# The end of a slot memory: sigmoids from exponentials, an early logarithm, one f32 product in place of two

## The chip, the cores and the metric

The kernel runs on 1 core of one Trainium2 chip. The metric is the time of one execution on the device in microseconds, the median of the runs shown. A profile of one execution, taken on the same core, shows every instruction of its engines: TensorE (PE, with its weight loads as PEld), VectorE (DVE), ScalarE (ACT), GpSimd (POOL) and the DMA queues (SP and ACT).

## The reference, cut to what matters

The program is one layer: an encoder, a block with state-space mixing, paged attention with 32 heads, and at the end a memory of 128 slots. The change touches this memory alone. For 1024 tokens with 512 features:

```python
query = hidden_states @ Wq.T
rq = query @ Wr.T
rk = aux_keys @ Wr.T
router_scores = jnp.einsum('bsr,nr->bsn', rq, rk) / np.sqrt(RDIM) + log_rel
top_scores, top_idx = jax.lax.top_k(router_scores, K)
attn = ... / np.sqrt(BOT) + log_rel[top_idx]      # query times the selected keys
w = jax.nn.softmax(attn, axis=-1)
aux_out = jnp.einsum('bsk,bskh->bsh', w, sel_vals)
aux_out = aux_out @ Wvd.T @ Wvu.T                  # 512 -> 32 -> 512
# uncertainty
var = jnp.var(h, axis=-1)
log_var = jnp.log1p(var)
norm_var = log_var / (jnp.mean(log_var) + 1e-06)
learned = (jax.nn.gelu(h @ Wu1.T + bu1) @ Wu2.T + bu2)[..., 0]
u = jnp.clip(norm_var * 0.5 + jax.nn.sigmoid(learned) * 2.5, 0.0, 5.0)
# gate
u_norm = jnp.clip((u - TAU_LOW) / (TAU_HIGH - TAU_LOW), 0.0, 1.0)
gate = jax.nn.sigmoid(gate_w1 * u_norm + gate_bias)
gate = jnp.where(gate < EARLY_EXIT, 0.0, gate)
return hidden_states + gate[..., None] * aux_out   # and x is added
```

## The kernel before

Each engine has one program, written out by hand in order; semaphores (`then_inc`, `wait_ge`) are the only coupling. A waiting instruction holds everything behind it on its engine. PSUM has 8 banks of 128 x 512 f32, addressed as `bank(n)`. Matmuls in f32 show in the profile as two records each, f16 ones as one.

The last stage begins when the products of the attention's output (L1958) are done. The tokens are 8 tiles of 128 or 2 halves of 512. In order, on TensorE:

- L1942 transposes the last hidden tiles; VectorE takes the statistics (L1553, L1554) and copies the transposed tile into `hT` (L1558).
- L1975 makes `rkT` from the keys, and L1977 multiplies the slot values by the downward matrix `Wvd`, in four pieces of 128 features: 128 slots x 32, which ScalarE copies to `AV` (L1099).
- L1982 makes the queries, two halves of four products each, which ScalarE copies to `queryT` (L1102); L1987 makes the router queries from them, copied to `rqT` (L1105).
- L1993 makes the router scores and L1998 the attention scores of all 128 slots. VectorE scales them (L1568, L1580), finds the eight largest (L1572, L1575), masks the others in four passes over all tiles (L1584 to L1587), takes the maximum (L1588) and negates it (L1589).
- L2003 and, after a Gelu of ScalarE (L1108), L2008 make the learned part of the uncertainty, one column per tile in bank 6.
- L2011 sums the logarithms of the variances over all partitions, by a product with a tile of ones. The logarithm (L1112) is ScalarE's, behind the Gelu.
- ScalarE and VectorE make the gate in turn: mean of the logarithms (L1592 to L1594), sigmoid (L1114), L1596 to L1600, sigmoid (L1116), threshold (L1602).
- ScalarE makes the eight exponentials of the softmax (L1119), each with its sum, VectorE the reciprocal times the gate (L1605, L1606) and scales the tiles (L1608). L2016 transposes them, L1123 copies them to `wTs`, one copy for each half.
- L2020 multiplies each half by `AV` in f32: 32 rows. ScalarE and VectorE split the result into two f16 parts (`aux16`, L1127 and L1612), as the upward matrix was split into `wvu16` (L1095, L1562) earlier in the stage. L2027 then makes the eight output tiles (4 times 128 features, 2 halves) as one f16 product each over 96 rows: high by high, high by low and low by high in one.
- VectorE adds `x2T` (L1618), to which GpSimd has added the hidden state (L744), and SP's queue stores each of the eight tiles of 256 KB (L589). The banks 4 to 7 are used in turn for the eight products.

ScalarE's functions need a table; the program that compiles the kernel puts an ACT_TABLE_LOAD ahead of a function whose table is not loaded. Copies need none of their own.

Of the kernel before, what the change touches and what calls it, by code (L numbers as in the profile page):

```python
# [14 lines left out]
F16 = mybir.dt.float16  # L15
# [7 lines left out]
P = 128  # L23
# [54 lines left out]
ROUND = 12582912.0  # L78
PI = 3.1415925
# [30 lines left out]
def encoder_attention_memory(nc, t):  # L110
    with ExitStack() as ctx:
# [3 lines left out]
        def sb(stack, name, shape, dt=F32):  # L115
            return stack.enter_context(nc.sbuf_tensor(name, shape, dt))
# [102 lines left out]
        with ExitStack() as st:  # L219
# [14 lines left out]
            AV = sb(st, "AV", [NSLOT, VB])  # L234
# [12 lines left out]
            aux16 = sb(st, "aux16", [3 * VB, TOK], F16)  # L247
            wvu16 = sb(st, "wvu16", [3 * VB, HID], F16)
# [88 lines left out]
        s_ax, s_axe, s_fo, s_fin, s_out = sem("s_ax"), sem("s_axe"), sem("s_fo"), sem("s_fin"), sem("s_out")  # L337
        s_axl = sem("s_axl")
# [409 lines left out]
        def _(act):  # L748
# [345 lines left out]
            for row in (0, VB):  # L1094
                act.activation(wvu16[row:row + VB, :], C("fwvu", VB), ACT.Copy, scale=WSCALE).then_inc(s_axe, 1)  # L1095
# [3 lines left out]
            act.activation(AV[:, :], bank(5)[:, 0:VB], ACT.Copy).then_inc(s_fe, 1)  # L1099
# [10 lines left out]
            act.wait_ge(s_bn, TILES)  # L1110

            act.activation(sm[:, 0, :], mv[:, :, 1], ACT.Ln, bias=1.0, accum_out=lsum[:, 0:1]).then_inc(s_lv, 1)  # L1112
            act.wait_ge(s_ler, 1)
            act.activation(sm[:, 1, :], bank(6)[:, 0:TILES], ACT.Sigmoid, bias=C("fbu2")).then_inc(s_sg, 1)  # L1114
            act.wait_ge(s_ga, 1)
            act.activation(sm[:, 4, :], sm[:, 3, :], ACT.Sigmoid, bias=C("fgb"), scale=C("fgw")).then_inc(s_gb, 1)  # L1116
            act.wait_ge(s_am, 1)
            for n in range(TILES):
                act.activation(asc[:, n, :], asc[:, n, :], ACT.Exp, bias=amx[:, n:n + 1],  # L1119
                               accum_out=wsum[:, n:n + 1]).then_inc(s_exw, 1)  # L1120
# [3 lines left out]
            for h in range(2):  # L1124
                act.wait_ge(s_ax, h + 1)
                for row in (0, 2 * VB):
                    act.activation(aux16[row:row + VB, HALF * h:HALF * h + HALF], bank(h)[0:VB], ACT.Copy).then_inc(s_axe, 1)  # L1127
# [3 lines left out]
        def _(dve):  # L1131
# [418 lines left out]
            for n in range(TILES + 1):  # L1550
# [4 lines left out]
                if n >= 1:  # L1555
# [5 lines left out]
            dve.wait_ge(s_axe, 2)  # L1561
            dve.scalar_tensor_tensor(out=wvu16[2 * VB:3 * VB, :], in0=C("fwvu", VB), scalar=WSCALE, in1=wvu16[0:VB, :],  # L1562
                                     op0=ALU.mult, op1=ALU.subtract).then_inc(s_axl, 1)
# [26 lines left out]

            dve.wait_ge(s_ler, 2)
            prep(dve.tensor_scalar(lsum[:, 1:2], bank(7)[:, 0:1], 1.0 / TOK, 1e-6, ALU.mult, ALU.add))  # L1592
            prep(dve.reciprocal(lsum[:, 1:2], lsum[:, 1:2]))
            prep(dve.tensor_scalar(sm[:, 2, :], sm[:, 0, :], lsum[:, 1:2], 0.5, ALU.mult, ALU.mult))  # L1594
            dve.wait_ge(s_sg, 1)
            prep(dve.scalar_tensor_tensor(out=sm[:, 3, :], in0=sm[:, 1, :], scalar=2.5, in1=sm[:, 2, :],  # L1596
# [3 lines left out]
            dve.tensor_scalar(sm[:, 3, :], sm[:, 3, :], 0.0, 1.0, ALU.max, ALU.min).then_inc(s_ga, 1)  # L1600
            dve.wait_ge(s_gb, 1)
            prep(dve.scalar_tensor_tensor(out=sm[:, 5, :], in0=sm[:, 4, :], scalar=0.05, in1=sm[:, 4, :],  # L1602
# [6 lines left out]
            for h in range(2):  # L1609
                sl = slice(HALF * h, HALF * h + HALF)  # L1610
                dve.wait_ge(s_axe, 2 * h + 4)
                dve.tensor_tensor(aux16[VB:2 * VB, sl], bank(h)[0:VB], aux16[0:VB, sl], ALU.subtract).then_inc(s_axl, 1)  # L1612
            dve.wait_ge(s_fa, 1)
            for n in range(2 * KC):
                m, h = n // 2, n % 2
                sl = slice(HALF * h, HALF * h + HALF)
                dve.wait_ge(s_fo, n + 1)
                dve.scalar_tensor_tensor(out=hT[:, m, sl], in0=bank(4 + n % 4), scalar=1 / WSCALE, in1=x2T[:, m, sl],  # L1618
                                         op0=ALU.mult, op1=ALU.add).then_inc(s_fin, 1)
# [3 lines left out]
        def _(pe):  # L1623
# [352 lines left out]
            for k in range(KC):  # L1976
                mm = pe.matmul(bank(5)[:, 0:VB], lhsT=C("fval")[:, NSLOT * k:NSLOT * k + NSLOT], rhs=C("fwvd")[:, VB * k:VB * k + VB],  # L1977
                               start=(k == 0), stop=(k == KC - 1))
            mm.then_inc(s_fp, 1)
            for h in range(2):  # L1980
# [3 lines left out]
                mm.then_inc(s_fp, 1)  # L1984
            for m in range(2):
# [3 lines left out]
            for m in range(2):  # L1989
                pe.wait_ge(s_fe, 5 + m)  # L1990
                for n in range(4):
# [8 lines left out]
                mm.then_inc(s_asp, 1)  # L2000
            for h in range(2):
# [8 lines left out]
            pe.wait_ge(s_lv, 1)  # L2010
            pe.matmul(bank(7)[:, 0:1], lhsT=ones[:, :], rhs=lsum[:, 0:1], start=True, stop=True).then_inc(s_ler, 1)  # L2011
# [6 lines left out]
            for h in range(2):  # L2018
                pe.wait_ge(s_wte, h + 1)
                pe.matmul(bank(h)[0:VB], lhsT=AV[:, :], rhs=wTs[:, HALF * h:HALF * h + HALF], start=True, stop=True).then_inc(s_ax, 1)  # L2020
            pe.wait_ge(s_axl, 3)
            pe.wait_ge(s_ga, 1)
# [104 lines left out]
```

## Time and profile before

| what | us |
|---|---|
| median of 3 runs | 1257.31 |
| lowest and highest of them | 1256.59, 1257.52 |
| the profiled execution | 1257.83 |
| its span, first to last instruction | 1256.0 |

The profile gives busy time of each engine, the chain of work that ended last (each step followed back to what released it), groups of instructions, and the timeline. A busy time of TensorE overlaps from product to product, since products are pipelined; steps of the chain do not overlap. The granted clock of TensorE is given as a share of full speed: 1.00 is 2.4 GHz and 0.50 is 1.2 GHz. Times in the rows are microseconds from the span's start.

### The profile page before, as it was taken

The page shows a single profiled execution, that of the slowest core. Times are in us where ns is not written, and L with a number is a line of the kernel's source. Part 1 is how long each engine was busy: PE and PEld are TensorE (multiplying, and loading weights), DVE is VectorE, ACT ScalarE, POOL GpSimd, SP SyncE. Part 2 cuts the span into 40 slices and gives each one's busy share as a digit, 9 for nine tenths or more (in the row PEclk, how much of TensorE's full clock was granted, in tenths as well). Part 3 has the DMA queues.
Part 4 walks back from the last instruction along what each step waited for, and adds up shares of the span by engine and source line. Part 5 has one row for each costly group of instructions (what it writes and reads, how often), then busy time and mean ns, then how long its engine had stood idle before and what let it go on. Part 6 is the DMA issues. An engine that isn't in the chain of part 4 may idle for free.

```text
span 1256.0 us, 32465 instructions
## 1 busy us (share of the span) xinstructions
PE 1186.7 (94%) x9481; PEld 763.9 (61%) x9481; DVE 853.2 (68%) x1880; ACT 743.9 (59%) x1701; POOL 658.6 (52%) x1097
## 2 busy tenths in 40 slices
PE   6989988998999998899999999999999989999995
PEld 2346554444545554688888888888888864444442
DVE  3385855646878888788888888888888865242345
ACT  2454554545567654677777787777778764232124
POOL 4220008665578856677777777777778720000020
PEclk9989989999999999899999999999999999999996
DMA  6200005579677734877777877777777779743001
GB/s 166 106 1 1 0 0 193 188 231 293 190 213 208 229 101 122 203 207 218 213 206 208 216 210 209 209 208 209 208 208 209 215 205 312 191 121 116 1 1 67
DMA packets 153164, 207.53 MB, mean 165 GB/s; under 512 B 16657, under 2 KB 107153, under 8 KB 152850
## 3 DMA queue, kind: packets, MB, share of 16 engines
q1 hardware_dynamic: 134562, 180.96, 51.9%
q10 hardware_dynamic: 18544, 25.86, 6.5%
q8 instruction: 29, 0.48, 0.2%
q14 instruction: 29, 0.24, 0.1%
HBM read 154.33 MB, written 52.43 MB: 165 GB/s over the span
## 4 chain that ended last, share of the span: by engine, by line
PE 80%; POOL 7%; issue 5%; DVE 4%; ACT 2%; DMA 2%; POOLq 1%; SPq 0%; DVEq 0%; ACTq 0%
PE psum L1878 14%; PE psum L1958 13%; PE psum L1907 13%; PE psum L1801 12%; PE psum L1892 9%; PE psum L1910 2%; PE psum L1815 2%; POOL KT L635 2%; PE psum L1890 2%; POOL ab L648 1%; POOL ab L642 1%; PE psum L1641 1%; PE psum L1633 1%; PE psum L1704 1%; PE psum L1880 1%
## 5 line engine op out<-in xcount | busy, mean ns | idle before, releaser
L1801 PE MATMUL psum<-w,x 128*128 128x512 f16 x1152 | 264.8, 382 | 1.9 <-DVE KT L1407 1.3
L1490 DVE CUSTOM_DVE_ANT_0 prob<-psum,mask,nrow 128x544 f32<-128x544 f32 x256 | 199.4, 779 | 89.7 <-PE psum L1880 87.0
L699 POOL TENSOR_SCALAR prob<-prob,ri 128x544 f32<-128x544 f32 x256 | 184.4, 720 | 108.2 <-DVE ri L1497 99.3
L1878 PE MATMUL psum<-kring,q 128*128 128x512 f16 x768 | 224.3, 383 | 5.8 <-DMA q<-q_s 3.5
L1034 ACT ACTIVATE phi<-psum 128x512 f16<-128x512 f32 (+1 forms) x256 | 166.0, 649 | 106.1 <-PE psum L1892 106.0
L1907 PE MATMUL psum<-phi,vring 128*128 128x128 f16 x2048 | 206.7, 219 | 1.7 <-DVE plo L1503 1.7
L1503 DVE TENSOR_TENSOR plo<-psum,phi 128x512 f16<-128x512 f32 (+1 forms) x256 | 193.7, 757 | 13.1 <-ACT phi L1034 4.8
L1026 ACT ACTIVATE prob<-prob,mx 128x544 f32<-128x544 f32 x256 | 191.7, 749 | 12.5 <-DVE mx L1490 5.9
L664 POOL COPY kring<-KT 128x256 f32 x512 | 188.4, 399 | 13.7 <-issue 6.0
L1801 PEld LDWEIGHTS psum<-w,x 128*128 128x128 f16 x1152 | 113.3, 99 | 124.1 <-issue 7.8
L1907 PE MATMUL psum<-plo,vring 128*128 128x128 f16 x1024 | 184.7, 219 | 0.0
L1958 PE MATMUL psum<-wo,o 128*128 128x512 f16 x768 | 168.6, 382 | 2.7 <-DVE o L1546 2.7
L1907 PEld LDWEIGHTS psum<-phi,vring 128*128 128x128 f16 x2048 | 168.1, 98 | 1.9 <-ACT phi L1034 1.9
L1892 PE MATMUL psum<-pkb,prob 128*128 128x128 f32 x1024 | 158.8, 278 | 0.7 <-POOL prob L699 0.7
L1880 PE MATMUL psum<-kring,q 128*128 128x32 f16 x768 | 137.6, 179 | 0.0
L1958 PEld LDWEIGHTS psum<-wo,o 128*128 128x128 f16 x768 | 75.5, 98 | 93.2 <-issue 5.2
L1892 PEld LDWEIGHTS psum<-pkb,prob 128*128 128x128 f32 x1024 | 114.5, 142 | 16.3 <-POOL prob L699 1.5
L1878 PEld LDWEIGHTS psum<-kring,q 128*128 128x128 f16 x768 | 75.4, 98 | 70.0 <-issue 4.3
L669 POOL TENSOR_TENSOR ab<-ab 128x512 f32<-128x512 f32 x64 | 81.1, 1268 | 59.3 <-DVE ab L1389 58.5
L744 POOL TENSOR_TENSOR x2T<-x2T,hT 128x4096 f32<-128x4096 f32 x1 | 9.3, 9319 | 182.9 <-DVE hT L1558 182.9
L1907 PEld LDWEIGHTS psum<-plo,vring 128*128 128x128 f16 x1024 | 100.2, 98 | 1.4
L1386 DVE TENSOR_TENSOR ab<-psum,tabs 128x512 f32<-128x512 f32 x80 | 55.1, 689 | 66.9 <-ACT stage L883 33.6
(284 smaller groups left out, 1899.6 us busy)
## 6 DMA issues: line engine op xcount, KB each, us to landing
vring<-vc_s SPq DMA_DIRECT2D x512, 128.0 KB, 3.1
q_s<-stage SPq DMA_DIRECT2D x16, 1024.0 KB, 5.5
o_s<-oring SPq DMA_DIRECT2D x32, 512.0 KB, 2.6
q<-q_s SPq DMA_DIRECT2D x31, 512.0 KB, 3.3
oland<-o_s SPq DMA_DIRECT2D x8, 1792.0 KB, 12.4
KT<-in_vc ACTq DMA_DIRECT2D x32, 256.0 KB, 3.3
vc_s<-KT ACTq DMA_DIRECT2D x32, 256.0 KB, 4.2
wland<-in_wqT SPq DMA_DIRECT2D x8, 1024.0 KB, 8.4
```

The costliest lines, as they stand in the source:

```text
L664: pool.tensor_copy(kring[:, par, n, :], KT[:, ds(page * (HK * S), HK * S)]).then_inc(s_kc, 1)
L699: pool.tensor_scalar(prob[:, slot, :], prob[:, slot, :], ri[:, slot:slot + 1], PSCALE, ALU.mult, ALU.mult).then_inc(s_pn, 1)
L1026: act.activation(prob[:, slot, :], prob[:, slot, :], ACT.Exp, bias=mx[:, slot:slot + 1], scale=-1.0, accum_out=rs[:, slot:slot + 1]).then_ ...
L1034: act.activation(phi[:, half, LC * u:LC * u + LC + P * u], turned(u), ACT.Copy).then_inc(s_ph, 1)
L1490: dve.tensor_tensor_reduce(out=prob[:, slot, :], in0=score(k), in1=mask[:, k // 8 % 2, :], scale=nrow[:, k // 8 % 2, group(k):group(k) + 1 ...
L1503: dve.tensor_tensor(plo[:, half, at], turned(u), phi[:, half, at], ALU.subtract).then_inc(s_pl, 1)
L1801: mm = pe.matmul(out, lhsT=lhsT, rhs=rhs, start=(k == 0 and a + b == 0), stop=(k == KC - 1 and a == 1))
L1878: pe.matmul(s[:, 0:LC].rearrange("p (a c) -> p a c", c=S), lhsT=q, rhs=kring16[:, par, 0:NPP, l, S * g:S * g + S], start=m == 0, stop=m == 2)
L1880: mm = pe.matmul(s[:, LC:LK], lhsT=q, rhs=kring16[:, par, NPP, l, S * g:S * g + S], start=m == 0, stop=m == 2)
L1892: mm = pe.transpose(bank(4 + u)[:, P * c:P * c + P], prob[:, slot, P * c:P * c + P], G("ident"))
L1907: pe.matmul(o, lhsT=vring[:, par, c, l, D * g:D * g + D], rhs=part[:, half, at], start=(c == 0 and l == 0 and part is phi), stop=False)
L1958: mm = pe.matmul(bank(m), lhsT=o16[:, par, a, r, P * m:P * m + P], rhs=wo16[:, par, b, r, :], start=first and par + r + n == 0, stop=last ...
```

## The change

- Both sigmoids are made from exponentials: ScalarE makes exp(−x), VectorE adds 1 and takes the reciprocal (`from_exponential`). The argument is kept from below −80 by a maximum (`FLOOR`), and its bias and scale are VectorE's work now. The gate's exponential stands between the fourth and the fifth of the softmax.
- The logarithm moves ahead of the queries' copies on ScalarE, its sum over the partitions between the two halves of the queries on TensorE (into a column of bank 5), and the mean's three small operations ahead of the scores on VectorE.
- L1977 is turned round and gives `AVT`, 32 x 128 slots. A new product multiplies it by the upward matrix, 128 slots x 512 (`AVW`, in bank 7, copied by ScalarE ahead of the queries).
- The eight output tiles are one f32 product each, `AVW` by `wTs`, over 128 slots. L2020, its copies, the f16 splits and `wvu16` are gone. The adds need no scale.
- 30 f16 products of 256 columns, which nothing reads, stand on TensorE between L2008 and the transposes of L2016.

```diff
@@ ScalarE
             act.wait_ge(s_pkb, 32)
-            for row in (0, VB):
-                act.activation(wvu16[row:row + VB, :], C("fwvu", VB), ACT.Copy, scale=WSCALE).then_inc(s_axe, 1)
             act.wait_ge(s_fp, 1)
             act.activation(rkT[:, :], bank(4)[0:RDIM, 0:NSLOT], ACT.Copy).then_inc(s_fe, 1)
             act.wait_ge(s_fp, 2)
-            act.activation(AV[:, :], bank(5)[:, 0:VB], ACT.Copy).then_inc(s_fe, 1)
+            act.activation(AVT[:, :], bank(5)[0:VB, 0:NSLOT], ACT.Copy).then_inc(s_fe, 1)
+            act.wait_ge(s_bn, TILES)
+            act.activation(sm[:, 0, :], mv[:, :, 1], ACT.Ln, bias=1.0, accum_out=lsum[:, 0:1]).then_inc(s_lv, 1)
+            act.wait_ge(s_aw, 1)
+            act.activation(AVW[:, :], bank(7), ACT.Copy).then_inc(s_awe, 1)
...
-            act.wait_ge(s_bn, TILES)
-
-            act.activation(sm[:, 0, :], mv[:, :, 1], ACT.Ln, bias=1.0, accum_out=lsum[:, 0:1]).then_inc(s_lv, 1)
-            act.wait_ge(s_ler, 1)
-            act.activation(sm[:, 1, :], bank(6)[:, 0:TILES], ACT.Sigmoid, bias=C("fbu2")).then_inc(s_sg, 1)
-            act.wait_ge(s_ga, 1)
-            act.activation(sm[:, 4, :], sm[:, 3, :], ACT.Sigmoid, bias=C("fgb"), scale=C("fgw")).then_inc(s_gb, 1)
+            act.wait_ge(s_ng, 2)
+            act.activation(sm[:, 1, :], sm[:, 1, :], ACT.Exp, scale=-1.0).then_inc(s_sg, 1)
             act.wait_ge(s_am, 1)
             for n in range(TILES):
+                if n == 4:
+                    act.wait_ge(s_ga, 1)
+                    act.activation(sm[:, 4, :], sm[:, 4, :], ACT.Exp, scale=-1.0).then_inc(s_gb, 1)
                 act.activation(asc[:, n, :], asc[:, n, :], ACT.Exp, bias=amx[:, n:n + 1],
                                accum_out=wsum[:, n:n + 1]).then_inc(s_exw, 1)
...
-            for h in range(2):
-                act.wait_ge(s_ax, h + 1)
-                for row in (0, 2 * VB):
-                    act.activation(aux16[row:row + VB, HALF * h:HALF * h + HALF], bank(h)[0:VB], ACT.Copy).then_inc(s_axe, 1)
@@ VectorE
-            dve.wait_ge(s_axe, 2)
-            dve.scalar_tensor_tensor(out=wvu16[2 * VB:3 * VB, :], in0=C("fwvu", VB), scalar=WSCALE, in1=wvu16[0:VB, :],
-                                     op0=ALU.mult, op1=ALU.subtract).then_inc(s_axl, 1)
+            dve.wait_ge(s_pkb, 32)
+            dve.wait_ge(s_ler, 1)
+            dve.tensor_scalar(lsum[:, 1:2], bank(5)[:, 2 * P:2 * P + 1], 1.0 / TOK, 1e-6, ALU.mult, ALU.add).then_inc(s_ng, 1)
+            dve.wait_ge(s_ng, 1)
+            prep(dve.reciprocal(lsum[:, 1:2], lsum[:, 1:2]))
+            prep(dve.tensor_scalar(sm[:, 2, :], sm[:, 0, :], lsum[:, 1:2], 0.5, ALU.mult, ALU.mult))
...
+            def from_exponential(n):
+                prep(dve.tensor_scalar(sm[:, n, :], sm[:, n, :], 1.0, None, ALU.add))
+                prep(dve.reciprocal(sm[:, n, :], sm[:, n, :]))
+
             dve.wait_ge(s_ler, 2)
-            prep(dve.tensor_scalar(lsum[:, 1:2], bank(7)[:, 0:1], 1.0 / TOK, 1e-6, ALU.mult, ALU.add))
-            prep(dve.reciprocal(lsum[:, 1:2], lsum[:, 1:2]))
-            prep(dve.tensor_scalar(sm[:, 2, :], sm[:, 0, :], lsum[:, 1:2], 0.5, ALU.mult, ALU.mult))
+            dve.tensor_scalar(sm[:, 1, :], bank(6)[:, 0:TILES], C("fbu2"), -FLOOR, ALU.add, ALU.max).then_inc(s_ng, 1)
             dve.wait_ge(s_sg, 1)
+            from_exponential(1)
...
-            dve.tensor_scalar(sm[:, 3, :], sm[:, 3, :], 0.0, 1.0, ALU.max, ALU.min).then_inc(s_ga, 1)
+            prep(dve.tensor_scalar(sm[:, 3, :], sm[:, 3, :], 0.0, 1.0, ALU.max, ALU.min))
+            prep(dve.tensor_scalar(sm[:, 4, :], sm[:, 3, :], C("fgw"), C("fgb"), ALU.mult, ALU.add))
+            dve.tensor_scalar(sm[:, 4, :], sm[:, 4, :], -FLOOR, None, ALU.max).then_inc(s_ga, 1)
             dve.wait_ge(s_gb, 1)
+            from_exponential(4)
...
-            for h in range(2):
-                sl = slice(HALF * h, HALF * h + HALF)
-                dve.wait_ge(s_axe, 2 * h + 4)
-                dve.tensor_tensor(aux16[VB:2 * VB, sl], bank(h)[0:VB], aux16[0:VB, sl], ALU.subtract).then_inc(s_axl, 1)
...
-                dve.scalar_tensor_tensor(out=hT[:, m, sl], in0=bank(4 + n % 4), scalar=1 / WSCALE, in1=x2T[:, m, sl],
-                                         op0=ALU.mult, op1=ALU.add).then_inc(s_fin, 1)
+                dve.tensor_tensor(hT[:, m, sl], bank(4 + n % 4), x2T[:, m, sl], ALU.add).then_inc(s_fin, 1)
@@ TensorE
-                mm = pe.matmul(bank(5)[:, 0:VB], lhsT=C("fval")[:, NSLOT * k:NSLOT * k + NSLOT], rhs=C("fwvd")[:, VB * k:VB * k + VB],
+                mm = pe.matmul(bank(5)[0:VB, 0:NSLOT], lhsT=C("fwvd")[:, VB * k:VB * k + VB], rhs=C("fval")[:, NSLOT * k:NSLOT * k + NSLOT],
                                start=(k == 0), stop=(k == KC - 1))
...
+                if h == 0:
+                    pe.wait_ge(s_fe, 2)
+                    pe.matmul(bank(7), lhsT=AVT[:, :], rhs=C("fwvu", VB), start=True, stop=True).then_inc(s_aw, 1)
+                    pe.wait_ge(s_lv, 1)
+                    pe.matmul(bank(5)[:, 2 * P:2 * P + 1], lhsT=ones[:, :], rhs=lsum[:, 0:1], start=True, stop=True).then_inc(s_ler, 1)
...
                 pe.wait_ge(s_fe, 5 + m)
+                pe.wait_ge(s_ng, 1)
...
+            pe.wait_ge(s_awe, 1)
...
-            pe.wait_ge(s_lv, 1)
-            pe.matmul(bank(7)[:, 0:1], lhsT=ones[:, :], rhs=lsum[:, 0:1], start=True, stop=True).then_inc(s_ler, 1)
+
+            warm = ones[:, :].bitcast(F16)
+            for _ in range(30):
+                pe.matmul(bank(2)[:, 0:2 * P], lhsT=warm[:, 0:P], rhs=warm, start=True, stop=True)
...
-            for h in range(2):
-                pe.wait_ge(s_wte, h + 1)
-                pe.matmul(bank(h)[0:VB], lhsT=AV[:, :], rhs=wTs[:, HALF * h:HALF * h + HALF], start=True, stop=True).then_inc(s_ax, 1)
-            pe.wait_ge(s_axl, 3)
-            pe.wait_ge(s_ga, 1)
             for n in range(2 * KC):
                 m, h = n // 2, n % 2
                 if n >= 4:
                     pe.wait_ge(s_fin, n - 3)
-                pe.matmul(bank(4 + n % 4), lhsT=wvu16[:, P * m:P * m + P], rhs=aux16[:, HALF * h:HALF * h + HALF],
+                pe.wait_ge(s_wte, h + 1)
+                pe.matmul(bank(4 + n % 4), lhsT=AVW[:, P * m:P * m + P], rhs=wTs[:, HALF * h:HALF * h + HALF],
                           start=True, stop=True).then_inc(s_fo, 1)
```

## Rows read from the trace of the kernel before

**Rows 1.** The profile page, part 4: the chain that ended last, by engine.

```profile
PE 80%; POOL 7%; issue 5%; DVE 4%; ACT 2%; DMA 2%; POOLq 1%; SPq 0%; DVEq 0%; ACTq 0%
```

**Rows 2.** The chain in order of time: start us, length us, engine, what.

```profile
1198.11 2.59 PE psum L1958 x12
...
1207.01 1.14 PE psum L1977 x8
...
1219.60 0.89 PE psum L1998 x8
...
1222.28 7.08 PE psum L2003 x16
...
1230.12 2.23 PE psum L2008 x16
...
1234.70 1.28 ACT L1119
...
1236.00 3.19 ACT asc L1119 x16
```

**Rows 3.** Timeline of the last stage: start us, length us, engine, line, operation, tiles.

```profile
1213.27 0.59 ACT L1102 ACTIVATE queryT<-psum 64x512 f32<-64x512 f32 x1 [4.89 <-PE psum L1982]
...
1216.60 1.91 PE L1987 MATMUL psum<-queryT,pkc 64*48 64x512 f32 x4
...
1219.16 1.28 ACT L1108 ACT_TABLE_LOAD   x1
...
1219.63 0.88 DVE L1568 SCALAR_TENSOR_TENSOR rsc<-psum,pkc 128x128 f32<-128x128 f32 x4 [12.45 <-PE psum L1993]
...
1225.94 0.69 ACT L1108 ACTIVATE uT<-psum,pkc 128x512 f32<-128x512 f32 x1 [5.51 <-PE psum L2003]
...
1230.08 1.28 ACT L1112 ACT_TABLE_LOAD   x1
...
1231.38 0.21 ACT L1112 ACTIVATE sm<-mv 128x8 f32<-128x8 f32 x1
...
1232.38 0.17 DVE L1589 TENSOR_SCALAR amx<-amx 128x8 f32<-128x8 f32 x1
...
1233.67 0.17 DVE L1598 TENSOR_SCALAR sm<-sm 128x8 f32<-128x8 f32 x1
1233.88 0.17 DVE L1599 TENSOR_SCALAR sm<-sm 128x8 f32<-128x8 f32 x1
...
1239.72 1.66 DVE L1608 TENSOR_SCALAR asc<-asc,sm 128x128 f32<-128x128 f32 x8
...
1241.22 0.60 ACT L1123 ACTIVATE wTs<-psum 128x512 f32<-128x512 f32 x1 [2.04 <-PE psum L2016]
...
1241.96 3.54 PE L2020 MATMUL psum<-wTs,AV 128*32 128x512 f32 x4
...
1248.00 4.87 DVE L1618 SCALAR_TENSOR_TENSOR hT<-psum,x2T 128x512 f32<-128x512 f32 x8 [0.56 <-PE psum L2027]
```

**Rows 4.** Stretches: length, busy us by engine (x count), TensorE's granted clock, DMA share, GB/s.

```profile
1207.50:1208.00 0.50, 0.50 (x5) 0.50 (x4) 0.00 (x0) 0.00 (x0) 0.50 (x1) 0.74 0.00 0
...
1211.00:1211.50 0.50, 0.50 (x2) 0.14 (x1) 0.00 (x0) 0.00 (x0) 0.50 (x1) 0.85 0.00 0
...
1231.50:1232.00 0.50, 0.50 (x6) 0.50 (x5) 0.50 (x1) 0.48 (x3) 0.00 (x0) 0.63 0.00 0
...
1242.04:1245.20 3.16, 3.16 (x4) 0.46 (x4) 0.06 (x1) 1.77 (x3) 0.00 (x0) 0.50 0.00 0
...
1245.00:1245.50 0.50, 0.50 (x1) 0.00 (x0) 0.35 (x1) 0.11 (x1) 0.00 (x0) 0.71 0.00 0
...
1250.50:1251.00 0.50, 0.50 (x2) 0.10 (x1) 0.50 (x2) 0.00 (x0) 0.00 (x0) 0.50 1.03 381
```

**Rows 5.** The stores of the output by tile: issues on SP's queue, and time to landing.

```profile
L589 SPq DMA_DIRECT2D out<-hT x8: 332/332/357, 1248.7 to 1252.9; - x8
...
DMA to landing us min/median/max: 2.1/2.4/2.7
```

More of the change, by code:

```diff
@@ L78 @@
 ROUND = 12582912.0
+FLOOR = 80.0
 PI = 3.1415925
@@ L233, in encoder_attention_memory @@
             rkT = sb(st, "rkT", [RDIM, NSLOT])
-            AV = sb(st, "AV", [NSLOT, VB])
+            AVT = sb(st, "AVT", [VB, NSLOT])
+            AVW = sb(st, "AVW", [NSLOT, HID])
             uT = sb(st, "uT", [P, TOK])
@@ L244, in encoder_attention_memory @@
             wTs = sb(st, "wTs", [NSLOT, TOK])
-            aux16 = sb(st, "aux16", [3 * VB, TOK], F16)
-            wvu16 = sb(st, "wvu16", [3 * VB, HID], F16)
         wolands = [htok[:, 0:REP, :], wol1[:, :, :]]
@@ L336, in encoder_attention_memory @@
         s_lv, s_sg, s_ga, s_gb = sem("s_lv"), sem("s_sg"), sem("s_ga"), sem("s_gb")
-        s_ax, s_axe, s_fo, s_fin, s_out = sem("s_ax"), sem("s_axe"), sem("s_fo"), sem("s_fin"), sem("s_out")
-        s_axl = sem("s_axl")
+        s_aw, s_awe, s_fo, s_fin, s_out = sem("s_aw"), sem("s_awe"), sem("s_fo"), sem("s_fin"), sem("s_out")
+        s_ng = sem("s_ng")
         s_seen = sem("s_seen")
```

## The prediction

> **What bounds the kernel now.** I read the shares of the whole first. TensorE carries 80% of the chain that ended last [rows 1], but nothing of that is touched: every edit lies behind the last product of the attention's output, in the last 52 us. So the question is what ends last in that stretch, and the chain in order of time answers it [rows 2]. The reader is to see four pieces in it: TensorE from 1206.6 to 1232.4 and a little over (small products, queries, scores, the uncertainty's products); from there to 1239.7 a ping-pong of small VectorE and ScalarE instructions, in which TensorE does nothing and a table load of 1.28 us stands; transposes, products and copies in turn until 1248.0; and adds and stores to 1256.0. Then I read the timeline for what runs beside the chain [rows 3], the stretches with TensorE's clock [rows 4], and the stores [rows 5].
>
> **A. The front of the stretch, to 1232.5: about 0.95 us later.**
> The small product is turned round: its 8 passes now move 128 columns where they moved 32. They took 1.14 us. Eight passes of 128 columns take 0.89 in the scores [rows 2]. So −0.2, and 0 at worst, since a weight load of 32 columns replaces one of 128.
> Between the two halves of the queries TensorE gets a product of 512 moving columns in f32, two passes. Sixteen such passes take 7.08 us, 0.44 each [rows 2]: +0.88. Then comes the column of ones, +0.28: two passes of one column, each half of what a pair of the 16 passes of L2008 costs (2.23/16 = 0.14 each) [rows 2], up to 0.5 at a low clock. Sum: −0.2 + 0.88 + 0.28 = +0.95, between 0.9 and 1.4.
> Waits that this adds: TensorE waits for the logarithm ahead of the second half of the queries. The logarithm follows the copy of the small product, which ended at 1207.01 + 1.14 = 1208.15 [rows 2]: 0.3, then a load of 1.28, 0.21 for the logarithm and as much for its sum [rows 3], so about 1210.2. TensorE comes there at some 1213.9 (it ended the first half just ahead of the copy at 1213.27; −0.2, +0.88), 3.7 us later. ScalarE waits for the slot-value product ahead of the first query copy, which moves from 1213.27 to about 1214.6 and ends at 1215.2. Its reader, L1987, starts only when both halves are done, 1216.6 before and 1217.5 now [rows 3], so 2.3 us cover it. VectorE's wait for the mean and its three small operations fall in the 12.45 us in which it idles ahead of L1568 [rows 3]. If any of these covers were gone it would cost the wait itself, once. The removed f16 copies on ScalarE and VectorE lay in idle time too and give nothing.
> VectorE's work from the router scores to the negated maximum is unbroken after that idle time, so it ends 0.95 later as well: at 1232.55 + 0.95 = 1233.5 (L1589 started at 1232.38 and took 0.17). TensorE's L2008 ends at 1232.35 + 0.95 = 1233.3. Both ends of the fork come together, and the mean of the logarithm, which stood behind them, is gone.
>
> **B. From the maximum to the first scaled tile: 7.17 us become 4.5, −2.65.**
> Before: 1232.55 to 1239.72. After: one VectorE operation (0.2) and one exponential (0.21 as L1112 [rows 3], up to 0.40 as one of a whole tile, 3.19/8), 0.45 with the hand-overs. Then ScalarE goes on without a break: the eight exponentials with their read-outs take 3.19 [rows 2], and the gate's exponential is put between the fourth and the fifth, +0.3. VectorE meanwhile runs eight small operations at the 0.21 us from L1598 to L1599, 1.7 us, against four tiles of exponentials, 1.6 us: a tie, at most 0.2 lost. The way from the last exponential to the first scaled tile stays 0.53 (1239.19 to 1239.72). Sum: 0.45 + 3.19 + 0.3 + 0.53 = 4.5. The table load of the exponentials is no longer behind a sigmoid but behind the second Gelu, some 1231.1 to 1232.4, ahead of its wait. That loads start ahead of the wait shows in L1108: load at 1219.16, input only at 1225.9 [rows 3]. If it is not so, 1.28 come back.
> The rows show what a load costs: the activation of L1112 starts 1.30 us after its load began [rows 3]. The Trainium skill (ScalarE: Activation LUTs, What ACT_TABLE_LOAD costs) adds a drain of about 1.38 us to each switch. By that section the sum would gain another 1.4 us; the trace shows 0.02 us between load and activation, and the measurement decides.
>
> **C. From the first scaled tile to the last add: 13.16 us become about 9.85, −3.3.**
> Before: 1239.72 to 1252.88 (adds from 1248.00 for 4.87 us). The copy of the first half started 1.50 after the first scaled tile and the next product 2.24 after it [rows 3]. There TensorE's clock was at 0.50 [rows 4], 1.2 GHz. At 2.4 GHz the transposes keep up with VectorE, which needs 0.2 a tile: I take −0.2, so 2.04. Then all eight products follow at once. Each is f32, 128 rows deep, 512 columns, two passes: 2 × 0.44 = 0.885 at the full clock [rows 2], 7.08 for eight. The second half's copy follows the first's by half of VectorE's eight tiles, 1.66/2 = 0.83 [rows 3], within the first product. The adds, 0.6 each, are faster than the products, so only the last one is behind them: 0.73. Sum: 2.04 + 7.08 + 0.73 = 9.85. Gone are the four low-clock passes of L2020 (3.54), the four copies behind them and the two subtractions.
> All hangs on the clock. At the low clock a pass is 0.88 (3.54 for four, L2020 [rows 3]), so eight products are 14.2 us, and part C loses 3.8 instead of gaining 3.3. The 30 unread products are there for it. They are f16 with 256 columns; twelve f16 products of 512 columns take 2.59 [rows 2], so 30 of half the size take 3.2 us at the full clock and 6.5 at the low. They start at 1233.3, when L2008 is done, and end between 1236.5 and 1239.8; the transposes are due at 1238.2. Where the clock falls in between they take about 4.8 to 5.5 and just fit; entirely at the low clock they push the end by up to 1.3. The rows show the clock following what TensorE did (the moment of a change is worked out from the mean of the half microsecond in which it falls): it fell at 1207.75 after the sparse work from 1204 on and rose at 1211.15 in the unbroken queries; it fell at 1231.65 in L2008 and rose at 1245.25 after four unbroken passes [rows 4]. Unbroken products up to the transposes and then unbroken f32 products should keep it up. The Trainium skill (TensorE: Matmul & The Clock Gate, What's actually happening) says that the low clock is the default and activity releases it. Its remark that the changes are not tied to the kernel's start makes my second case possible in any run: the clock falls across the gap around the transposes.
>
> **D. The tail: −0.4.** The last add ended at 1252.88 and the span at 1256.0, 3.1. A store of 256 KB lands in 2.4 in the middle, 2.1 to 2.7 in all [rows 5]: the adds came faster than the transfers went. At 0.885 a tile the queue is nearly empty, so 2.7. Bounds 0 and −0.6.
>
> **Sum.** 0.95 − 2.65 − 3.3 − 0.4 = −5.4: span 1250.6, profiled run 1252.4 (it lay 1.83 over its span). Its time of 1257.83 was 0.5 over the median of 1257.31, so the median after is 1251.9; I say 1252.0. From the bounds: A +0.45 later, B +0.3, unread products +1.3, D +0.4 on one side; on the other a clock that never falls, B −0.1 and D −0.2.
>
> **Rivals.**
> 1. The clock drops once inside the eight products. A low stretch lasted 3.4 us (1207.75 to 1211.15) [rows 4] and costs half of it, 1.7: 1253.7. For it: transposes come at half density with 0.7 us of nothing behind. Against: the unread products end right ahead.
> 2. A hidden load or a hand-over turns up on the path (the exponentials' load behind the wait, 1.28, or VectorE's eight operations holding up the fifth exponential): 1253.3.
> 3. Slower: the unread products do not raise the clock and the eight products run at 1.2 GHz throughout. Part C is then +3.8 instead of −3.3: 1252.0 + 7.1 + 0.2 for the transposes = 1259.3. It decides from 10.8 us of low clock on (5.4 gained, half of the low time lost). Against: four passes alone raised it at 1245.25. That the work at the end is bound by the stores, so that nothing of C comes through, is excluded: eight stores of 256 KB are 5.5 us at the 381 GB/s seen [rows 4], under 7.08.
>
> **How the numbers follow.** Forecast 0.66, rival 1 0.16, rival 2 0.10, rival 3 0.03, another loss that takes all but 2.5 us 0.05. The likeliest's own range is 1251.0 to 1253.0; to hold 8 in 10 it must take in rival 1: 1250.8 to 1254.0. What a measurement of this kernel can tell from no change is 0.2%, 2.5 us, so faster is under 1254.8: forecast, rivals 1 and 2 and a little, 0.93; same 0.04; slower 0.03.
>
> **What would show it.** In the profile after: no sigmoid and three loads in the last stage, none of them between the maximum and the exponentials; L2008's successor products unbroken from about 1233.3; first scaled tile near 1238.0; eight f32 products about 0.885 apart at clock 1.00; last store issued near 1247.9. Wrong would be: passes 0.88 apart at the end, a wait of ScalarE for VectorE over 0.3 us ahead of the fifth exponential, or a TensorE wait ahead of the second half of the queries.

## The result, and the profile after

| | before | after |
|---|---|---|
| median, us | 1256.95 (4 runs, 1255.36 to 1257.52) | 1249.36 (4 runs, 1248.93 to 1249.48) |
| span of the profiled execution | 1256.0 | 1247.5 |

The ratio is 0.9941, with a 95% interval of 0.9924 to 0.9958: 7.6 us faster. Forecast were 1252.0 and a range from 1250.8 to 1254.0, so the direction was right, the gain was larger than forecast, and the time lies 1.4 us below the range. Of all runs reported here one, an execution of before_again, stood in a slower state (1395.1 us at a mean granted clock of 0.834) and is left out of every comparison.

First the shares. The page of the changed kernel, part 4, answers to [rows 1]: TensorE has the same share of the chain.

```profile
PE 80%; POOL 6%; DVE 5%; issue 4%; ACT 2%; DMA 2%; POOLq 1%; ACTq 0%; SPq 0%; DVEq 0%
```

Then the chain of the changed kernel in order of time (start, length, engine, what), the counterpart of [rows 2]. Its line numbers differ from those of the kernel before: L1978 is the small product turned round, L1983 are the queries, L1988 is the new product and L1990 the column of ones; L1567 scales the first router scores and L1587 takes the maximum; L2011 and L2016 are the uncertainty's products, L2021 the unread ones, L2026 the transposes, L2033 the last products and L1620 the adds.

```profile
1202.02 0.61 ACT htok L1091
...
1205.27 0.99 PE psum L1978 x8
1206.26 3.58 PE psum L1983 x8
1209.83 1.05 PE psum L1988 x2
1210.88 0.31 PE psum L1990 x2
1211.20 3.58 PE psum L1983 x8
...
1217.81 0.88 DVE rsc L1567 x4
...
1229.31 1.23 DVE amx L1587
...
1233.14 1.55 ACT asc L1119 x8
...
1235.21 0.30 DVE asc L1614
1235.56 1.70 PE psum L2026 x8
1237.26 7.06 PE psum L2033 x16
1244.34 0.69 DVE hT L1620
```

From 1217.8 to 1230.7 the chain now runs through VectorE, where [rows 2] had TensorE's products. The two products that the change adds (L1988, L1990) stand ahead of it with 1.36 us. At the end 16 passes follow each other in 7.06 us, and only one add stands behind them.

The timeline of the changed kernel shows the gate (columns as in [rows 3]): the load of the exponentials' table begins behind the second Gelu and is over 1.4 us before its first use, and the two exponentials that replace the sigmoids take 0.21 each.

```profile
1228.19 1.28 ACT L1113 ACT_TABLE_LOAD   x1
...
1230.03 5.10 PE L2021 MATMUL psum<-ones 128*128 128x256 f16 x30
1230.56 0.17 DVE L1588 TENSOR_SCALAR amx<-amx 128x8 f32<-128x8 f32 x1
1230.64 0.22 DVE L1596 TENSOR_SCALAR sm<-psum,pkc 128x8 f32<-128x8 f32 x1
1230.89 0.21 ACT L1113 ACTIVATE sm<-sm 128x8 f32<-128x8 f32 x1 [1.42 <-DVE sm L1596]
...
1232.93 0.21 ACT L1118 ACTIVATE sm<-sm 128x8 f32<-128x8 f32 x1 [0.29 <-DVE sm L1605]
...
1244.34 0.69 DVE L1620 TENSOR_TENSOR hT<-psum,x2T 128x512 f32<-128x512 f32 x1 [0.17 <-PE psum L2033]
```

The stretches (columns as in [rows 4]) show the clock: from the entry into the stage to the last add it fell once, at the end of L2016 (at 0.62 between 1230.0 and 1230.5), rose while the unread products ran, and was full under the last ones. In the queries, where it fell at 1207.75 before, it did not fall. The view of the stores answers to [rows 5]: all land in 2.0 to 2.1 us.

```profile
1207.50:1208.00 0.50, 0.50 (x3) 0.18 (x2) 0.00 (x0) 0.49 (x3) 0.50 (x1) 1.00 0.00 0
...
1230.00:1230.50 0.50, 0.50 (x5) 0.42 (x5) 0.50 (x1) 0.00 (x0) 0.00 (x0) 0.62 0.00 0
1233.50:1234.00 0.50, 0.50 (x7) 0.40 (x5) 0.24 (x2) 0.50 (x4) 0.00 (x0) 0.97 0.00 0
1237.00:1244.00 7.00, 7.00 (x18) 3.02 (x17) 4.67 (x7) 0.71 (x2) 0.00 (x0) 1.00 0.50 186
```

```profile
DMA to landing us min/median/max: 2.0/2.0/2.1
```

### The profile page after: what moved, and what is told of

Same layout as the page of the kernel before. It is cut to its first block, busy times and chain, and to the rows that moved or that the text cites. A ratio compares the mean times of both kernels' runs of the same rounds, so it can differ in the third digit from the quotient of the medians.

```text
span 1247.5 us, 32542 instructions
## 1 busy us (share of the span) xinstructions
PE 1187.9 (95%) x9517; PEld 766.4 (61%) x9517; DVE 855.0 (69%) x1884; ACT 739.4 (59%) x1695; POOL 658.1 (53%) x1097
## 4 chain that ended last, share of the span: by engine, by line
PE 80%; POOL 6%; DVE 5%; issue 4%; ACT 2%; DMA 2%; POOLq 1%; ACTq 0%; SPq 0%; DVEq 0%
PE psum L1879 14%; PE psum L1959 13%; PE psum L1908 13%; PE psum L1802 11%; PE psum L1893 9%; PE psum L1911 2%; PE psum L1816 2%; PE psum L1891 2%; PE psum L1634 2%; PE psum L1642 2%; POOL KT L635 1%; POOL ab L648 1%; PE psum L1705 1%; PE psum L1881 1%; POOL x L632 1%
```

## The experiments

Every profile is cut at the same moments: the start of the last copy of the hidden state (L1091, called the entry here; the instructions ahead of it are the same), the first router score on VectorE, the end of the negated maximum, the first scaled tile, the end of the last add, and the end of the span. The stage is all from the entry to the end of the span. A to D are the parts of the prediction; all in us. In the rows of a run the line numbers are those of its own kernel.

| profile | entry | A: to the scores | to the maximum | B: to the scaled tile | C: to the last add | D: to the end | stage |
|---|---|---|---|---|---|---|---|
| before | 1203.76 | 15.87 | 12.92 | 7.17 | 13.15 | 3.10 | 52.24 |
| before_again | 1200.22 | 17.55 | 12.92 | 7.05 | 12.70 | 3.10 | 53.28 |
| before_third | 1202.61 | 15.86 | 12.93 | 7.37 | 12.94 | 3.09 | 52.19 |
| after | 1202.02 | 15.79 | 12.92 | 4.48 | 9.82 | 2.46 | 45.48 |
| after_again | 1197.55 | 17.43 | 12.91 | 4.48 | 9.81 | 2.46 | 47.05 |
| after_third | 1197.73 | 17.44 | 12.92 | 4.49 | 9.81 | 2.47 | 47.13 |
| no_unread | 1201.99 | 17.44 | 12.91 | 4.48 | 12.13 | 2.47 | 49.41 |
| gate_alone | 1200.52 | 16.39 | 12.92 | 4.48 | 12.84 | 3.09 | 49.68 |
| products_only | 1201.50 | 17.12 | 12.92 | 6.99 | 11.08 | 2.46 | 50.60 |
| front_unread | 1196.96 | 15.79 | 12.92 | 4.49 | 9.81 | 3.98 | 46.94 |
| late_slots | 1197.00 | 14.29 | 12.92 | 4.40 | 9.80 | 2.48 | 43.90 |
| late_front | 1202.47 | 14.29 | 12.92 | 4.39 | 9.81 | 2.46 | 43.87 |
| late_split | 1201.82 | 14.28 | 12.93 | 4.39 | 8.46 | 2.83 | 42.89 |
| split_front | 1200.54 | 14.28 | 12.92 | 4.39 | 8.46 | 2.82 | 42.87 |

**before_again, after_again, before_third, after_third.** No edit: the two kernels again.

> The kernel before once more, for a second profile. Theory 1 (TensorE's clock falls and rises at moments of its own, which lie otherwise against the kernel in each execution): the start of the last copy of the hidden state, 1203.76 in the first profile, is off by 1 us or more, and the clock's fall in the queries (1207.75 to 1211.15) lies elsewhere or is absent; the last stage, 52.2 us from that copy to the end, then comes out by 1 to 1.7 us shorter. Theory 2 (the edit itself holds the clock and starts the stage earlier): the same moments within 0.3 us and the fall in the queries again.

> The changed kernel once more. Theory 1: the start of the last copy of the hidden state, 1202.02 in its first profile, moves by 0.5 us or more, and in some profile the clock falls in the queries, with 1.4 us more in the last stage (45.5 in its first profile). Theory 2: 1202.0 and 45.5 again within 0.3 us, clock full from 1202 to 1230.

> The kernel before a third time. If the time ahead of the edited stage varies by itself: the last copy of the hidden state starts anywhere between 1197 and 1204, and the stage takes 52 to 53.5. If the edit had moved it (through places in memory, say): 1200 or later, where the changed kernel and its variants start it at 1197 to 1202.

> The changed kernel a third time. From the maximum to the first scaled tile 4.5, to the last add 9.8, to the end 2.5, whatever the clock does; to the first router score 15.8 with the full clock in the queries and 17.4 with a fall. The last copy of the hidden state anywhere between 1197 and 1204.

Measured: medians 1254.78 and 1253.43 of the kernel before under its new names, 1247.80 and 1249.84 of the changed one (ratios 0.9937, 0.9919 to 0.9954, and 0.9961, 0.9947 to 0.9975). The entry of the kernel before lay at 1203.76, 1200.22 and 1202.61, that of the changed one at 1202.02, 1197.55 and 1197.73. So theory 2, the same moments within 0.3 us, is refuted. Theory 1 holds in part. The entry moves, and the fall in the queries came in the second profile of the changed kernel, with 1.57 us more. But in before_again the fall neither left the place nor made the stage shorter: the stage was 1.04 us longer where 1 to 1.7 shorter had been forecast.

In the second profile of the changed kernel the small product took 1.58 us where the first had 1.06, and half of the queries 4.77 where it had 3.65 (timeline, TensorE):

```profile
1200.72 1.58 PE L1978 MATMUL psum<-pkc 128*32 128x128 f32 x8
1202.23 4.77 PE L1983 MATMUL psum<-hT,pkc 128*64 128x512 f32 x8
...
1208.29 3.65 PE L1983 MATMUL psum<-hT,pkc 128*64 128x512 f32 x8
```

and the stretches of that profile show where the clock falls and where it rises. The fall is 3.6 us after the entry, against 4.0 in the first profile of before (1207.74 and 1203.76):

```profile
1201.00:1201.50 0.50, 0.50 (x6) 0.43 (x4) 0.00 (x0) 0.16 (x1) 0.50 (x1) 0.61 0.00 0
...
1204.50:1205.00 0.50, 0.50 (x2) 0.14 (x1) 0.00 (x0) 0.00 (x0) 0.50 (x1) 0.97 0.00 0
```

In before_again the same low stretch lasts from 1203.7 to 1210.5, twice as long as in the other profiles, though TensorE's queries are unbroken from 1205.0 on. That is why its part A is 17.55:

```profile
1203.50:1204.00 0.50, 0.50 (x4) 0.50 (x5) 0.14 (x1) 0.27 (x1) 0.50 (x1) 0.70 0.00 0
...
1210.50:1211.00 0.50, 0.50 (x2) 0.14 (x1) 0.00 (x0) 0.00 (x0) 0.50 (x1) 0.98 0.00 0
```

Over all 14 profiles this fall, where there is one, comes 3.5 to 4.0 us after the entry, while the small product runs. What varies is whether it comes, and in one case how long it lasts.

Whether the edit also moves the entry is not settled. The entry of before_third, 1202.61, was allowed by both of its theories. All four profiles with the old products (gate_alone too) have it at 1200.2 or later, those with the new ones between 1197.0 and 1202.5. In time, the kernel before was run 81 more times in three groups (1250.8 to 1261.4, mean 1255.3), and the changed kernel's 18 further times have a mean of 1248.6 (1244.1 to 1251.1). The difference is 6.7 us, but 8.0 and 5.5 in the two groups taken by themselves. The stage alone gives 52.6 − 46.6 = 6.0 from three profiles of each, which among themselves differ by 1.1 and 1.7. The 0.7 us between the two differences is within the error, so a share of the part ahead is neither shown nor excluded.

**no_unread.** The changed kernel without this:

```diff
-            warm = ones[:, :].bitcast(F16)
-            for _ in range(30):
-                pe.matmul(bank(2)[:, 0:2 * P], lhsT=warm[:, 0:P], rhs=warm, start=True, stop=True)
```

> The changed kernel without the 30 unread products. If they hold the clock up: the transposes and the first of the eight last products run at 0.50, passes 0.85 us apart for up to 3.4 us or more, so 1.7 to 4 us slower than the changed kernel (1251 to 1253.5). Rival, the unread products only fill: no difference, the last products 0.43 a pass from the first on.

Measured: median 1252.26, ratio 0.9972 (0.9949 to 0.9994), and part C 12.13 instead of 9.81. The timeline (TensorE) and the stretches show it: transposes and the first of the last products at 0.50, the rise only at 1243.3.

```profile
1237.16 1.97 PE L2023 MATMUL psum<-pkb,asc 128*128 128x128 f32 x8 [5.38 <-DVE asc L1614]
1238.97 9.26 PE L2030 MATMUL psum<-wTs,AVW 128*128 128x512 f32 x16
```

```profile
1233.00:1233.50 0.50, 0.00 (x0) 0.00 (x0) 0.43 (x3) 0.50 (x5) 0.00 (x0) 0.53 0.00 0
1237.00:1242.50 5.50, 5.34 (x12) 2.98 (x13) 2.18 (x9) 1.19 (x2) 0.00 (x0) 0.50 0.00 0
1243.00:1243.50 0.50, 0.50 (x2) 0.16 (x1) 0.48 (x1) 0.00 (x0) 0.00 (x0) 0.72 0.85 315
```

The unread products are worth 2.3 us in this stage, by one profile of no_unread. Without them the change still gains, but its part C is then only 0.6 to 1.0 us shorter than in the kernel before (12.70 to 13.15): most of what C gains is the clock. The same unread products in the kernel before were not tried, so how much of C they would give there, without the new product, is open.

**gate_alone.** (A first form, gate_only, did not build and gave no result.) On the kernel before, only the gate and the logarithm; the column of ones goes between the halves of the queries:

```diff
+                if h == 0:
+                    pe.wait_ge(s_lv, 1)
+                    pe.wait_ge(s_fe, 2)
+                    pe.matmul(bank(5)[:, 2 * P:2 * P + 1], lhsT=ones[:, :], rhs=lsum[:, 0:1], start=True, stop=True).then_inc(s_ler, 1)
...
+                if n == 4:
+                    act.wait_ge(s_ga, 1)
+                    act.activation(sm[:, 4, :], sm[:, 4, :], ACT.Exp, scale=-1.0).then_inc(s_gb, 1)
```

> The kernel before with the gate and the logarithm changed, the slot values and the last products as before, no unread products. From the last copy of the hidden state to the end, by the terms of the prediction: 52.2 to 53.3 of before, -2.65 for part B, about 0 for the column of ones that moves (0.3 in, 0.44 out), so 49.6 to 50.7. If the sum over all parts hides that B gave nothing: over 51.5.

Measured: stage 49.68, at the lower end of the forecast, part B 4.48 against 7.05 to 7.37, median 1252.54. In the ratio this is not told from no change (0.9986, 0.9964 to 1.0009): the times spread by some 10 us, while the profile tells parts of it to 0.1.

**products_only.** The changed kernel with the sigmoids, the late logarithm and its column behind L2008, as before:

```diff
+            act.wait_ge(s_ler, 1)
+            act.activation(sm[:, 1, :], bank(6)[:, 0:TILES], ACT.Sigmoid, bias=C("fbu2")).then_inc(s_sg, 1)
+            act.wait_ge(s_ga, 1)
+            act.activation(sm[:, 4, :], sm[:, 3, :], ACT.Sigmoid, bias=C("fgb"), scale=C("fgw")).then_inc(s_gb, 1)
```

> The changed kernel with the gate and the logarithm of the kernel before, with the new slot-value product, the f32 last products and the 30 unread ones. By the terms: +0.7 for the product at the front, -3.3 and -0.5 for parts C and D, so 49.1 to 50.2 from the last copy of the hidden state. Rival, the unread products end 1.7 us earlier against the transposes than in the changed kernel and the clock falls among the last products: 1.7 more, 50.8 to 51.9.

Measured: stage 50.60, median 1252.82, ratio 0.9986 (0.9964 to 1.0009). The rival's mechanism came: C is 11.08, and the stage lies between the forecast and the rival's range, 0.2 us from the latter. The timeline (TensorE) shows the unread products done at 1234.5, an idle time of 4.37 us, and last products of 8.32 us; the stretch shows the fall.

```profile
1231.07 3.43 PE L2008 MATMUL psum<-ones 128*128 128x256 f16 x30
1238.87 1.90 PE L2013 MATMUL psum<-pkb,asc 128*128 128x128 f32 x8 [4.37 <-DVE asc L1602]
...
1240.56 8.32 PE L2020 MATMUL psum<-wTs,AVW 128*128 128x512 f32 x16
```

```profile
1239.50:1240.00 0.50, 0.50 (x4) 0.43 (x3) 0.50 (x4) 0.09 (x1) 0.00 (x0) 0.57 0.00 0
1242.50:1243.00 0.50, 0.50 (x2) 0.26 (x1) 0.26 (x1) 0.00 (x0) 0.00 (x0) 0.52 0.00 0
```

So 30 is a number for the short way of the new gate: with 7.8 us to fill (1231.07 to 1238.87), the same 30 end too early. The two halves of the change lean on each other.

**front_unread.** 14 unread products in TensorE's wait for the last copies of `hT`:

```diff
+            pe.wait_ge(s_hT, TILES - 3)
+            front = ones[:, :].bitcast(F16)
+            for _ in range(14):
+                pe.matmul(bank(4)[:, 0:2 * P], lhsT=front[:, 0:P], rhs=front, start=True, stop=True)
             pe.wait_ge(s_pkb, 32)
```

> The changed kernel with 14 more unread products in TensorE's 1.6 us of waiting ahead of the router keys. If the fall of the clock in the queries is due to this gap, it is gone whatever the moments of the clock: 45.5 from the last copy of the hidden state in every execution, where the changed kernel had 45.5 and 47.05, so 0.5 to 1 us faster in the median. Rival, the gap is not its cause: the fall appears still, at 47.

Measured: median 1248.89, ratio 0.9958 (0.9941 to 0.9976). The clock was full from 1197 to 1212 and A was 15.79. The stage is 46.94 because its last store took 3.5 us to land where all others of the changed kernels took about 2: the only such case. That its median would be 0.5 to 1 us lower than the changed kernel's is not shown (1249.36, 1247.80 and 1249.84 there). Over all profiles: with these 14 products (front_unread, late_front, split_front) there was no fall in any of 3; without them there was one in 8 of 11, and none in after, late_slots and late_split. That fits, but three profiles don't settle it, since the clock stays full without them too. All four profiles with the old products had the fall, and four of the seven with the new ones and without the 14, so whether the change itself makes it rarer is open as well.

**late_slots, late_front.** The product with the upward matrix and the column of ones move behind L2011 (L2003 before), `AVW`'s copy behind the second Gelu, the mean's three operations behind the maximum, and the gate's exponential ahead of the sixth of the softmax; late_front adds the 14 products above.

```diff
-                if h == 0:
-                    pe.wait_ge(s_fe, 2)
-                    pe.matmul(bank(7), lhsT=AVT[:, :], rhs=C("fwvu", VB), start=True, stop=True).then_inc(s_aw, 1)
...
+            pe.matmul(bank(3), lhsT=AVT[:, :], rhs=C("fwvu", VB), start=True, stop=True).then_inc(s_aw, 1)
+            pe.wait_ge(s_lv, 1)
+            pe.wait_ge(s_rse, 4)
+            pe.matmul(bank(4)[:, 0:1], lhsT=ones[:, :], rhs=lsum[:, 0:1], start=True, stop=True).then_inc(s_ler, 1)
             pe.wait_ge(s_fe, 8)
```

> The changed kernel with the product of slot values and upward matrix and the column of ones put behind the uncertainty's products, where TensorE waits for a Gelu, and the gate's exponential ahead of the sixth. In the changed kernel VectorE's unbroken work from the router scores to the maximum ends last, and the two products stand ahead of it with 1.36 us. If that is so: 1.0 to 1.4 us less from the last copy of the hidden state, 44.1 to 45.9. If TensorE's chain to the uncertainty bound it: no gain or 0.5 us more.

> The kernel with the late slot product and 14 unread products more in TensorE's wait ahead of the router keys. If that wait is what makes the clock fall in the queries: 14.3 us from the last copy of the hidden state to the first router score, 43.9 to the end, whatever the moments of the clock. Rival: the fall appears all the same, 1.6 more.

Measured: stages 43.90 and 43.87. That is 1.6 less than the first profile of the changed kernel, whose clock was full in the queries too, where 1.0 to 1.4 were forecast: 1.50 of it in A and 0.08 in B. The medians, 1249.77 (ratio 0.9954, 0.9940 to 0.9968) and 1248.20 (0.9943, 0.9925 to 0.9961), do not tell them from the changed kernel. A is 14.29 where the changed kernel with the same full clock has 15.79. The timeline of late_slots (L2005 is the moved product, L2008 the column of ones, L2011 the uncertainty's second product) shows the moved product beside the Gelu that TensorE waits for. L2011 now starts 0.5 us behind the Gelu's end, but still ends, at 1224.1, just ahead of the maximum at 1224.2:

```profile
1220.86 1.12 PE L2005 MATMUL psum<-pkc,AVT 32*128 32x512 f32 x2
1220.96 0.69 ACT L1108 ACTIVATE uT<-psum,pkc 128x512 f32<-128x512 f32 x1 [2.75 <-PE psum L2002]
1221.91 0.38 PE L2008 MATMUL psum<-lsum,ones 128*128 128x1 f32 x2
...
1222.15 1.93 PE L2011 MATMUL psum<-pkc,uT 128*128 128x1 f32 x16
```

**late_split, split_front.** `AVW` and `wTs` as f16 high and low parts (the low ones by subtractions on VectorE), three f16 products for each output tile; the late product as in late_slots; split_front adds the 14 products.

```diff
-                pe.matmul(bank(4 + n % 4), lhsT=AVW[:, P * m:P * m + P], rhs=wTs[:, HALF * h:HALF * h + HALF],
-                          start=True, stop=True).then_inc(s_fo, 1)
...
+                pe.matmul(bank(4 + n % 4), lhsT=AVW[:, 0, P * m:P * m + P], rhs=wTs[:, 0, sl], start=True, stop=False)
+                pe.matmul(bank(4 + n % 4), lhsT=AVW[:, 1, P * m:P * m + P], rhs=wTs[:, 0, sl], start=False, stop=False)
+                pe.wait_ge(s_ng, h + 3)
+                pe.matmul(bank(4 + n % 4), lhsT=AVW[:, 0, P * m:P * m + P], rhs=wTs[:, 1, sl],
+                          start=False, stop=True).then_inc(s_fo, 1)
```

> The kernel with the late slot product, and the last products made of three f16 products each, high and low parts of both factors, instead of one in f32. Three f16 products of 512 columns are 0.65 us (2.59 for twelve), the f32 one took 0.86: eight give 5.2 instead of 6.9; VectorE's low part of the first half costs 0.7 ahead of the third product, of which the two first hide 0.43. From the first scaled tile to the last add 9.8 becomes 8.3 to 8.6, and 42.4 to 43.0 from the last copy of the hidden state. If the stores then bound it (eight are 5.5 us at 381 GB/s), the tail after the last add grows from 2.5 to 3.1 and 0.6 of the gain is lost.

> All that helped together: the late slot product, the last products in three f16 ones, and 14 unread products in TensorE's wait ahead of the router keys. If the terms add: 14.3 + 12.9 + 4.4 + 8.5 + 2.8 = 42.9 from the last copy of the hidden state, as with late_split alone, since there the clock happened not to fall in the queries; in the times, where late_split has the fall in some executions and this has it in none, some 0.8 us less on the mean, 3.6 less than the changed kernel (1245). Rival: the part ahead of the stage spreads by more than that and the times show no difference to the changed kernel that can be told.

Measured: stages 42.89 and 42.87, as forecast, medians 1248.77 (ratio 0.9956, 0.9939 to 0.9974) and 1246.56 (0.9911, 0.9887 to 0.9935). C fell by 1.35 against the changed kernel, and D grew by 0.37 as the adds now come faster than the stores. The chain of split_front shows two new bounds: the unread products run up to the transposes, and VectorE's adds, not the products, set the pace at the end.

```profile
1227.61 4.96 PE psum L2026 x30
1232.58 1.61 PE psum L2033 x8
...
1234.84 0.42 DVE wTs L1618
1235.26 0.19 issue
1235.45 5.14 DVE hT L1624 x8
```

Its stage is 3.7 us shorter than the mean of the changed kernel's three, and 2.6 shorter than the one of them with a full clock in the queries. Its times (1245 was forecast) stand beside a kernel before with a median of 1259.4, about 4 us above that of the other groups, so how far it beats the changed kernel in time is not measured. Fewer unread products for this shorter way were not tried.

## Why the prediction was right or wrong

**Two steps failed: the base on which the sum stood, and A, the front of the stretch (+0.95).** The first pair of profiles differs by 8.5 us of span where 5.4 were forecast. The missing 3.1 are, by the table of the profiles, 1.74 in the entry, which the sum put at no change, 1.03 in A (−0.08 instead of +0.95), 0.24 in D, and 0.04 and 0.03 in B and C.

A was mis-sized in two ways that hid each other. At an equal clock it costs more than forecast. Late_slots shows the front without the two products, 14.29, and with them it is 15.79: +1.50, of which 1.05 and 0.31 are in the chain, where 0.88 and 0.28 were forecast, and the rest is in resuming the queries. The profiles with one low stretch of 3.4 us in the front say the same: 15.87 and 15.86 before, 17.43 and 17.44 after, +1.57. The −0.2 for the small product turned round is not there. It compared 1.14 us, within which the clock fell (1207.74), with passes at the full clock. The earlier the clock fell, the longer the old form took (timeline of before, before_third and before_again; the fall is 0.8, 0.6 and 0.3 us behind its start), and in the trace the passes of both forms start 0.11 us apart at the full clock:

```profile
1206.94 1.21 PE L1977 MATMUL psum<-pkc 128*128 128x32 f32 x8
```

```profile
1205.78 1.43 PE L1977 MATMUL psum<-pkc 128*128 128x32 f32 x8
```

```profile
1203.39 1.67 PE L1977 MATMUL psum<-pkc 128*128 128x32 f32 x8
```

So the term was too small by about 0.6. And A was worked out as if the fall of the clock at 1207.75 belonged to the kernel. In the changed kernel the front took 15.79 without the fall and 17.43 with it, 1.64 more. In the first pair the kernel before had the fall and the changed one had not: +1.5 and −1.6 gave −0.08. That A came out near nothing there is luck of the clock.

The base was the other half. The prediction treated the 1203.76 us ahead of the stage as fixed and three runs within 1 us as the whole spread. The six profiles of the two kernels have the entry at 1197.6 to 1203.8, and the kernel before ran from 1250.8 to 1261.4 when timed 81 times. The three runs that stood as base, median 1257.31, lay 2.0 above the mean of those 81: the forecast gain of 5.3 taken from 1255.3 gives 1250.0, which is below the stated range too. The stage alone gained 6.0 on the mean of three profiles each, against 5.4 forecast. What moves the entry was not found. The Trainium skill (TensorE: Matmul & The Clock Gate, What's actually happening) says that the gate's timing does not restart with a kernel. The trace agrees in part: under the same code the fall in the front came in two profiles of the changed kernel and not in the third, and in the kernel before it lasted 3.4, 6.8 and 3.4 us; but where it came, it came within the same half microsecond of the work (3.5 to 4.0 us after the entry, eight times). The prediction used that sentence only for a fall inside the eight products, where it bears on the front as well. The three medians of the changed kernel, 1249.36, 1247.80 and 1249.84, lie around 1249; a range as wide as this spread would have held them.

**B, −2.65, was right**: 4.48 to 4.49 in the three profiles of the changed kernel against 4.5 forecast, and 7.05 to 7.37 before. ScalarE waited 0.29 for VectorE ahead of the fifth exponential, just under the bound that the prediction had named. With the gate's exponential ahead of the sixth it is 4.40, so the tie cost 0.1. One load left the path, and its 1.28 is within the 2.7 gained. With the drain that the Trainium skill (ScalarE: Activation LUTs, What ACT_TABLE_LOAD costs) adds, B would have gained 4.1; it did not in any of the profiles.

**C, −3.3, was right** in size (9.82 against 9.85), with its condition: the unread products must end close to the transposes. Rival 1, one fall under the last products for 1.7, did not come in the changed kernel but did in products_only (11.08, 1.3 more), where 4.4 us of idle time lay ahead of the transposes. Most of this gain is the unread products' (2.3 of 3.3), as the prediction said of the clock. Rival 3 needed a clock that stays low through all eight products, 7.1 us. Without unread products it rose at 1243.3, after 4.3 us of unbroken f32 passes, and that cost 2.3. In before_again it rose only after 5.5 us of unbroken passes, the longest wait of the 14 profiles, so 2.3 is not the worst that can come. But under unbroken work no low stretch came near the 10.8 us from which rival 3 would have turned the sign.

**D, −0.4, was −0.64**: with the adds 0.86 apart each store found the queue empty and landed in 2.0, where the prediction had kept 2.4 to 2.7.

**The covers held.** The logarithm was ready at 1208.2 and TensorE came for it at 1210.8; the first query copy moved to 1211.4 and its reader started at 1214.7. Rival 2, a load on the path, did not come.

## What to carry to other kernels

A clock fall that one profile shows in an unchanged stretch is no constant of the kernel: price each edit at an equal clock, check that both rows of a comparison stand at the same clock from start to end, and put the fall into the range on both sides. Measure a stage of 50 us by its own moments in several profiles, since the time of the 1250 us kernel spread by 10.6 us and the stage by 1.1 to 1.7. Unread products pay when they reach up to the next dense work; how many that takes depends on the length of the wait, and an edit that shortens or lengthens it needs the number set anew.

## What the runs showed of the hardware

The f32 products of 512 columns came 0.86 to 0.88 us apart at 2.4 GHz (16 passes in 7.06 us), four times an f16 one (2.59 for twelve). Three f16 products (0.65) in place of one f32 took 1.35 us off part C. Two f32 passes over 32 rows took 1.05 us in the chain of the changed kernel, no less than the 0.88 of two passes over 128 rows in an unbroken run. Eight f32 passes of 32 columns under a weight of 128 and eight of 128 columns under a weight of 32 started 0.11 us apart alike at the full clock (L1977 of before, L1978 of after). In 8 of the 11 profiles without unread products ahead of it the clock fell while the small product ran, 3.5 to 4.0 us after the entry, and stayed low for 3.4 us in seven of them and 6.8 in one. The time ahead of the stage spread by 6.8 us over 14 profiles of ten kernels (1196.96 to 1203.76), and why was not found. One store of 256 KB took 3.5 us to land where the rest took 2.0 to 2.7, and why was not found.
